# Graph network layers: an added wait on landed rows ahead of each group's gathers in the first round

## The edit

Ahead of each group's gathers in the first round, from the second group on, POOL also waits until the semaphore of the previous group's slot has reached the count of all its eight gathers (16 for each). The wait on `s_msg` stays where it was. Nothing else is changed, and the second and third rounds are as before.

```diff
             def zero_acc(read, count):
                 pool.wait_ge(read, count)
                 pool.memset(acc[:, :], 0.0).then_inc(s_zero, 1)
 
+            def rows_landed(g):
+                pool.wait_ge(r_land[g % NS], (g // NS + 1) * (16 * TPG))
+
             def gather_group(g, table, lists, ring):
...
             for g in range(NG):
                 if g >= NEAR:
                     pool.wait_ge(s_msg[(g - NEAR) % 2], (g - NEAR) // 2 + 2)
+                if g:
+                    rows_landed(g - 1)
                 gather_group(g, xw_rows, srci, slots)
```

## The program it belongs to

```python
def _L0_gnn_ref(x, edge_index, edge_attr, W, edge_w, b):
    src, dst = (edge_index[0], edge_index[1])
    xw = x @ W                                   # 6250 x 128
    ew = edge_attr @ edge_w                      # 100000 x 128
    msg = xw[src] * ew
    out = jax.ops.segment_sum(msg, dst, num_segments=x.shape[0])
    return out + b
...
x = _layernorm(x + _L0_gnn_ref(x, edge_index, edge_attr_16, L0_gnn_W, L0_gnn_edge_w, L0_gnn_b), axis=-1)
x = _layernorm(x + _L1_gnn_ref(x, edge_weight, edge_type_8, src, dst, L1_gnn_weight, L1_gnn_bias), axis=-1)
x = _layernorm(x + _L2_gnn_ref(x, edge_index, ...), axis=-1)
x = _layernorm(x + _L3_gnn_ref(x, edge_index, batch0, ...), axis=-1)
```

## Where the time went without the edit

| | |
|---|---|
| median of three timed runs | 5869.15 us |
| the profiled execution's own time | 5808.96 us |
| its span | 5807.0 us |
| PE, DVE, ACT, POOL busy over the span | 61%, 41%, 23%, 43% |
| mean granted TensorE clock | 0.776 |
| first-round gathers, first and last start | 81.3 and 1585.4 us |
| second-round gathers, first and last start | 1664.4 and 2842.7 us |
| ACT's count copies of the first round, busy, and idle just ahead of them | 194.8 us, 960.2 us |
| of that idle time, ended by something the profile doesn't show ("remote") | 658.4 us |

### Its profile

How to read it: one execution, slowest core, us unless ns; L and a number is a source line. 1 busy time by engine, 2 the same in 40 slices (tenths; PEclk the granted TensorE clock), 3 DMA queues, 4 the chain that set the end, 5 groups by cost and what they waited for, 6 DMA issues and landing times. The chain is left out here.

```text
span 5807.0 us, 66376 instructions
## 1 busy us (share of the span) xinstructions
PE 3565.6 (61%) x22480; PEld 2267.2 (39%) x22480; DVE 2355.4 (41%) x5012; ACT 1317.1 (23%) x3052; POOL 2476.6 (43%) x2412
## 2 busy tenths in 40 slices
PE   3555656666655656666522222222677799999997
PEld 3333333333333434443322222222567455555554
DVE  6343433343434545455344444444577303121203
ACT  1111211212121222211133333333466201010101
POOL 3655444554546666666566666666311000000000
PEclk7778788788777878877755555555699899999998
DMA  2222222222222222222255555555667686767674
GB/s 84 75 69 92 81 77 90 81 81 90 81 85 75 91 83 87 84 88 87 80 150 159 162 159 162 161 163 160 214 231 247 234 309 228 301 241 301 239 302 168
DMA packets 509159, 863.93 MB, mean 149 GB/s; under 512 B 111675, under 2 KB 284775, under 8 KB 508868
## 3 DMA queue, kind: packets, MB, share of 16 engines
q1 hardware_dynamic: 345136, 545.24, 26.8%
q0 software_dynamic: 90496, 189.62, 11.8%
q10 hardware_dynamic: 73236, 125.49, 5.9%
HBM read 632.93 MB, written 227.18 MB: 148 GB/s over the span
## 5 line engine op out<-in xcount | busy, mean ns | idle before, releaser
L724 POOL DMA_INDIRECT big<-xw_rows,srci x784 | 784.0, 1000 | 790.8 <-DVE big L1882 494.6
L754 POOL DMA_INDIRECT big<-axt_rows,srci x784 | 802.4, 1023 | 436.2 <-issue 342.0
L1569 PE MATMUL psS<-big,xsb 128*128 128x448 f16 x2744 | 971.1, 354 | 16.2 <-issue 8.4
L1569 PE MATMUL psA<-big,xsb 128*128 128x448 f16 x2744 | 970.6, 354 | 0.0
L724 POOL DMA_INDIRECT big<-ht_rows,reli x784 | 780.7, 996 | 436.1 <-issue 230.2
L1350 PE MATMUL psA<-xsb 128*128 128x416 bf16 x1960 | 444.1, 385 | 530.0 <-ACT xsb L853 398.2
L1350 PE MATMUL ps<-xsb 128*128 128x416 bf16 x1960 | 486.4, 404 | 363.3 <-issue 187.8
L1449 PE MATMUL ps<-identh,xsb 128*128 128x128 bf16 x784 | 101.4, 310 | 676.5 <-DVE xsb L2055 497.6
L1324 PE MATMUL psS<-big 128*128 128x128 f32 x3136 | 444.0, 302 | 74.2 <-DMA big<-ht_rows,reli 66.2
L1824 DVE TENSOR_SCALAR xsb<-iotaS,keys 128x512 bf16<-128x512 f16 x980 | 285.4, 357 | 499.7 <-remote 183.2
L1350 PEld LDWEIGHTS psA<-xsb 128*128 128x128 bf16 x1960 | 202.5, 107 | 731.0 <-ACT xsb L853 424.6
(11 more groups left out here) (273 smaller groups left out, 4929.5 us busy)
## 6 DMA issues: line engine op xcount, KB each, us to landing
big<-A_rows SPq DMA_DIRECT2D x112, 2744.0 KB, 13.5
A_rows<-xsb ACTq DMA_DIRECT2D x196, 416.0 KB
xg_rows<-big SPq DMA_DIRECT2D x98, 512.0 KB
big<-xg_rows SPq DMA_DIRECT2D x98, 512.0 KB
marks_rows<-big SPq DMA_DIRECT2D x98, 354.0 KB
big<-marks_rows SPq DMA_DIRECT2D x98, 354.0 KB
big<-srcq_list SPq DMA_DIRECT2D x98, 256.0 KB
ht_rows<-big ACTq DMA_DIRECT2D x28, 512.0 KB
```

Of the source, the lines that this page charges most:

```text
L724: pool.indirect_dma_start(ring[g % len(ring)][:, j * D:(j + 1) * D], None, table[:, :], bass.IndirectOffsetOnAxis(ap=lists[:, g * TPG + j: ...
L754: pool.indirect_dma_start(wide[g % NS][:, j, :], None, axt_rows[:, :], bass.IndirectOffsetOnAxis(ap=srci[:, g * TPG + j:g * TPG + j + 1], ...
L1569: m = pe.matmul(sums, xs[:, t, k, :], Aring[:, r, :, t, :], start=(t == 0), stop=(t == NB - 1))
```

## Forecast, written ahead of the run

The compute leading to DVE's message was taken to bound the first round; the wait's 65 us was set against 494.6 us of slack, so only the gain counted: 5869 - 39 = 5830 us, range 5700 to 5930.

## On the chip

Faster: a run takes 4.5% less time than it did.

The changed kernel takes 5600.47 us (median of four runs, 5569.64 to 5607.45) against 5866.7 us beside it: a ratio of 0.9548, 95% interval 0.9515 to 0.9582. The two profiled executions have spans of 5605.0 and 5807.0 us. The profiled execution of before (5808.96 us) lies under its timed runs, so the two differences, 202.0 us in the spans and 266.2 us in the times, aren't the same.

A forecast was written before the change was run, and what follows sets the result against it.

The forecast's parts named there:

- What bounds the round: First round: the compute leading to DVE's message holds it, not POOL's gathers; 16.1 us a group, about 6 us spare.
- The price of the wait: POOL in the first round: each later group of a burst starts 1.3 us later, about 50 groups, 65 us.
- The gain: First round: pauses with nothing in flight let other engines' transfers or signals through sooner; 0.4 us a group, 39 us.
- The case that was named but not weighed: First-round stall of ACT wholly from long bursts: round falls 1.5 us a group or more, to 5720 us or below.
- The way to the slower side: ACT's first-round stall ends only with the whole burst, pauses give nothing, 50 x 1.3 = 65 us added: 5934 us.

## Review

### Why the prediction was wrong in size

**The main cause.** The kernel took 5600.47 us where it had taken 5866.7 (ratio 0.9548), because the wait breaks POOL's gathers into runs of one group. In the kernel before, POOL mostly gathered for 20 to 31 us on end. Once it had done so for more than about 6 us, ACT waited 7.5 to 11 us on average for TensorE's counts, measured from the start of the last matmul of a bank; with POOL paused it waited 0.58 us. That stalled the compute which leads to DVE's message. The pause of 2.3 us after each group cut the mean wait of ACT for a bank of counts from 3.26 to 1.76 us and the round from 15.1 to 12.4 us a group. That it is the pause was shown twice over: a fixed pause of 1.9 us by small memsets, with no wait on landed rows, gave the same ratio (0.955), and the same wait instruction on a group that had always landed gave no gain (0.9992). Why long runs of gathers make TensorE's results late stays open, and so does whether the matmuls end late or only their semaphore's increments come late, as the profile models the matmuls' ends.

- *What bounds the round.* The prediction said that the compute leading to the message held it, and not the gathers. As a statement on which wait ended last that was right: DVE waited 1.7 us for rows in the whole round. But the compute was itself slowed by the gathers. With the gathers left out a group took 8.7 us and not 15.1, and the kernel 5187.0 us.
- *The price of the wait.* It was put at 1.3 us for some 50 groups, 65 us of POOL's time. The rows land 1.2 us after the last gather ends, against the 1.5 that were read, but POOL starts again only about 2.3 us after that end, and since POOL no longer waits for DVE, 94 of its waits end with a landing, 218.3 us in all:

```profile
  DMA big<-xw_rows,srci: 218.3, 94
  DVE big L1887: 18.1, 1
```

  The term was too small by a factor of three: the wait binds for nearly every group and not for some 50, and it takes 2.3 us each time and not 1.3. The cost was more than paid back: the 494.6 us in which POOL had waited for DVE's message shrank to 18.1 us.
- *The gain.* This is the step that failed. The prediction took it as possible that outstanding gathers hold up the other engines' transfers or signals, and allowed "0.4 us a group, 98 x 0.4 = 39 us". Measured were 263.1 us in the round, 2.7 us a group. The direction was right. Of the two ways, transfers were not held up (a store's packets took 1.25 us in both kernels), and the results of TensorE were. The size was a guess with no row behind it, and the stall was read too small: the prediction took ACT's wait of 6.45 us just behind the last gather, and not the one of 16.52 us that ended at 632.51, while POOL was still gathering. Two of DVE's messages were 7.65 us apart (612.34, 619.99), but the next came only at 644.50, 24.51 us later. A group took 15.3 us from gather to gather (the 16.1 us of the prediction count in the 69.8 us that POOL waited ahead of the first), so the stall was worth up to 7 us a group; with the gathers left out a group took 6.4 us less (8.7 against 15.1 us from bank to bank). The bound on the other side was the gathers themselves: eight of 1.25 us and a pause, which measured 2.3 us afterwards, are 12.3 us, and the changed kernel took 12.9 us from gather to gather. As an estimate, 98 x (15.3 - 12.3) = 294 us; 5869 - 294 is 5575 us.
- *The case that was named but not weighed.* The prediction gave 1.5 us a group or more and "5720 us or below" for a stall that is wholly an effect of long runs. That case came true: without long runs the lateness shrank to 1.76 us, and with runs of 5 us it was gone. It went past its figure, to 5600 us, outside the range that ended at 5700. It had no price of its own; the forecast stayed at 0.4 us a group.
- *The way to the slower side* (stalls end only with the whole run, and its lengthening comes through: 5934 us) supposed that pauses give nothing. With a pause after every four gathers the mean wait for a bank was 0.39 us, as with plain loads in place of the gathers, and no bank waited over 4 us; there the pauses' own price showed, with 14.4 us a group and a ratio of 0.9876.

### What to carry to other kernels

Where POOL gathers by lists for more than a few microseconds without a break, look at how late PE's results reach the engines that wait for them: an idle time that ends with "remote", or with a PE instruction that had long begun, just behind the last gather. A pause of 2 us after about 10 us of gathers gave back 4.5% of this kernel; twice as many pauses gave back only 1.2%, as the gathers, which already held the round, then took 14.4 us a group and not 12.4. When a row shows a stall, look at the rows ahead of it for a longer one. And when an engine stalls beside another's burst, size the gain between two rows, the pace in a calm stretch and the pace that the bursting engine can keep, rather than by a cautious guess.

### What the runs showed of the hardware

- In the kernel before, late results from TensorE set in some 6 us into an unbroken run of indirect gathers: mean waits of 0.41 and 0.54 us up to 6 us in, 7.49 us from 6 to 9 us in, 11.04 us from 9 to 12. With a pause after each eight gathers they were 1.60, 2.60 and 2.03 us from 3, 6 and 9 us on. Halving the bytes of the rows left it as it was (3.34 us mean against 3.26), and plain loads of as many rows and bytes never brought it on (0.39 us), though the DMA engines were busier then (a share of 0.47 between 300 and 700 us, against 0.25 before).
- The second round, whose gathers were not changed, has late banks in all kernels (mean 2.8 to 3.2 us) and takes about 12 us a group, where its gathers need about 10 us. Whether pauses would help or cost there was not tried.
- What makes the results late is open. One thing goes with it: in the kernels with many late banks, many records are missing as well. Of the 1568 landing increments of the first round's count stores 954 are recorded before, 974 with the wait that always passes, 996 with half the bytes, 1028 after, 1124 with the fixed pause, 1513 with a pause after every four gathers, 1532 with the gathers left out and 1568 with plain loads. Of the 12544 landing increments of the first round's gathers 2604 are recorded before and 4530 after, though both traces have 12544 packets of 4 bytes on the gathers' queue in that round, one for each, and every wait on them was passed; with plain loads all 12544 increments are recorded. So the records are missing and not the increments. The Trainium skill, page "NOTIFIC — the notification-queue block", section "Overflow: three behaviours, one of which stalls the engine", states that the block which writes such records holds its producers up when its internal pipeline is full, sooner than lose a record inside. That would fit a delay that begins only after some microseconds, but by that rule no record would be lost inside the block, and here many are missing, so the trace agrees with it in part at most. Nor is it shown that the recorder slows the kernel: the runs of the change and of the experiments carry spans and clocks, and none is known to have run without it.
- TensorE's granted clock was higher where PE stood idle less: 0.81 of full speed (a mean over its two levels, 2.4 and 1.2 GHz) between 300 and 1300 us before, with PE busy for 614 of the 1000 us, and 0.90 after, with 752. With plain loads it was 0.98 between 300 and 700 us, with PE busy for 385 of the 400 us. That is a small part of the gain at most: the count matmuls were busy for 426.0 us after and 444.1 before, 18 us of the 263.1.
